# A state-space mixer over 512 tokens: from two token halves with pairs of states to one pass, state by state

### Which function is being tuned?

```python
x = x + mamba(layernorm(x))        # "mixing"
x = x + ffn(layernorm(x))          # layer 0 of the feed-forward
x = x + attention(layernorm(x))    # only the first 16 tokens of a sequence get more than a bias
x = x + ffn(layernorm(x))          # layer 1, same weights

def mamba(x):                      # d_inner 256, 16 states, 4 taps
    x_b, z = split(x @ W_in)
    xc = silu(causal_conv(x_b))
    delta_raw, B, C = split(xc @ W_xproj)
    delta = softplus(delta_raw @ W_dt + b_dt)
    # for every token t, channel d, state s
    h = exp(delta * A) * h + delta * B * xc          # a scan over tokens
    y = sum_s(h * C) + D_param * xc
    return (y * silu(z)) @ W_out

def ffn(x):                        # ternary weights, 128 -> 512 -> 512 -> 512 -> 128
    h = silu(x @ w1.T * s1) * (x @ w2.T * s2)
    h = gelu(h @ h1.T * sh1)
    h = gelu(h @ h2.T * sh2)
    return h @ w3.T * s3
```

### Which lines change?

One front of 512 tokens (`M`) replaces `M` and `N`. The mixing is one piece `X` over all 512 own tokens, with one state at a time: one input multiply of 128x1024 and two scans of 512 for states 0 to 14; the last state is scanned in halves (`A.scanh`, `B.scanh`) and multiplied with C on VectorE (`gh`). Nothing is carried between halves, so `keep` goes, as does `pa` (pair sums on GpSimd in even cores). The sums of the halves lie in banks 6 and 7, the prefix has two banks instead of three, and half `B` now has the wider set of banks in the feed-forward. Both layers of the feed-forward of `A` and `B` follow the mixing. The orders of all engines are new, and the odd core's program is one body instead of a near and a far part.

```diff
-        FM = Front(N2, x_own[:, :], (6, 7), True, ...)
-        FN = Front(N2, None, (6, 7), True, ...)
+        FM = Front(H, x_own[:, :], (6, 7), True, ...)
...
-        PREFIX_BANKS = (0, 4, 5)
-        FIRST_INPUT = bank(2).rearrange("p (s t) -> p s t", s=2)
+        PREFIX_BANKS = (4, 5)
+        def inputs(n):
+            return PS[:, 0:2, :] if n % 2 == 0 else PS[:, 2:4, :]
...
-        A = sb("A", [P, NA, DT, 2, N2])
-        U = sb("U", [P, NU, DT, 2, N2])
+        A = sb("A", [P, NA, DT, H])
+        U = sb("U", [P, NU, DT, H])
...
                     for d in range(DT):
-                        for s in range(2):
-                            n = 2 * p + s
-                            ended(act.activation(A[:, ..., d, s, :], FRONT[FRONT_OF[h]].dl[:, d, :], ACT.Exp, scale=a_neg[:, d, n:n + 1]), h)
+                        ended(act.activation(A[:, n % NA, d, :], FM.dl[:, d, :], ACT.Exp, scale=a_neg[:, d, n:n + 1]), "X")
...
-                def u(h, p):
-                    for d, to in enumerate((FIRST_INPUT, b)):
-                        ended(dve.tensor_tensor(to, dx[:, d, :].unsqueeze(1).broadcast_to([P, 2, N2]), b, ALU.mult), h)
+                def u(_, n):
+                    ended(dve.tensor_tensor(inputs(n), FM.dx[:, :, :], bank(b_bank(n)).unsqueeze(1).broadcast_to([P, DT, H]), ALU.mult), "X")
...
-                    for d, inputs in enumerate((FIRST_INPUT, b)):
-                        for s in range(2):
-                            before = carried[:, p, d, s:s + 1] if h == "B" else 0.0 if R.first else state[:, p, d, s:s + 1]
-                            ended(dve.tensor_tensor_scan(U[...], A[...], inputs[:, s, :], before, ALU.mult, ALU.add), h)
-                def keep(h, p):
-                    ended(dve.tensor_copy(carried[:, p, :, :], U[:, ..., N2 - 1]), h)
+                    for d in range(DT):
+                        ended(dve.tensor_tensor_scan(U[:, n % NU, d, :], A[:, n % NA, d, :], inputs(n)[:, d, :], before(n, d),
+                                                     ALU.mult, ALU.add), "X")
+                def scanh(h, _):
+                    for d in range(DT):
+                        first = before(n, d) if h == "A" else U[:, n % NU, d, N2 - 1:N2]
+                        ended(dve.tensor_tensor_scan(U[:, n % NU, d, X.part], A[:, n % NA, d, X.part], inputs(n)[:, d, X.part], first,
+                                                     ALU.mult, ALU.add), h)
+                def gh(h, _):
+                    u = U[:, n % NU, :, X.part]
+                    ended(dve.tensor_tensor(u, u, cs[:, n % 2, X.part].unsqueeze(1).broadcast_to([P, DT, N2]), ALU.mult), h)
...
-                    for s in range(1 if paired else 2):
-                        last = mm(py, mat("ident"), U[:, (MIX[h].before + p) % NU, :, s, :], start=(p == 0 and s == 0), ...)
+                        for half in "AB":
+                            last = mm(MIX[half].py, mat("ident"), U[:, p % NU, :, MIX[half].part], start=(p == 0), stop=False)
...
 SECOND, VectorE:
-... A.u7 A.keep6 A.scan7 C.known B.u0 A.keep7 B.scan0 B.u1 B.scan1 A.y1 B.u2 A.y0 B.scan2 B.u3 A.yz A.res B.scan3 B.u4 B.scan4
-B.u5 A.fn0 B.scan5 A.fh0 B.u6 B.scan6 A.fx0 B.u7 B.scan7 A.mu0 A.mu1 A.mu2 ... B.y1 B.y0 B.yz A.ll0 B.res ...
+... X.u12 X.scan12 X.u13 X.scan13 X.u14 P.acc14 X.scan14 X.u15 P.V15 P.acc15 A.scanh B.scanh A.gh B.gh A.y0 A.y1
+A.yz B.y0 B.y1 B.yz A.res B.res A.fn0 A.fh0 A.fx0 B.fn0 B.fh0 B.fx0 A.mu0 A.mu1 A.hi0 B.mu1 B.mu0 ...
 SECOND, ScalarE:
-... B.cc7 A.si0 A.si1 A.si2 A.si3 A.ge1 ... A.ge2 B.fs0 B.fl0 B.fr0 B.si1 B.si0 B.si3 B.si2 A.gg0 ... A.fs1 A.fl1 A.fr1 B.gg3 ...
+... X.cc15 A.fs0 B.fs0 A.fl0 A.fr0 B.fl0 B.fr0 A.si0 A.si1 B.si1 B.si0 A.si2 A.si3 B.si3 B.si2 A.gt0 ... B.gt0 B.ge0 A.gg0 ...
```

More of the change, by code:

```diff
@@ L15 @@
 DT = DI // P
-NP = NS // 2
+LAST = NS - 1
 HID = 512
@@ L85 @@
[L85 to L88, removed]
@@ L122 @@
+A.gg5 A.gg7 A.gg6 B.gg5 B.gg4 B.gg7 B.gg6
 """,
     "dve": """
[L124 to L127, removed]
@@ L132 @@
-B.mu7 B.hi6 B.hi7 B.lo6 B.lo7 B.ll4 B.ll5 B.ll6 B.ll7 A.fres1 B.fres1
+C.pick C.conv C.aneg P.norm M.norm P.bdr P.bhi P.blo C.some P.re0 P.re1 M.bhi M.bdr M.blo P.dl P.R1 P.R0 C.known P.dx M.dl M.dx
+X.u0 P.acc0 X.scan0 P.acc1 P.acc2 X.u1 X.u2 X.scan2 X.scan1 P.acc3 P.acc4 X.u3 P.acc5 X.scan3 P.V7 P.acc7 P.acc6 X.u4 X.scan4
+P.acc9 P.acc8 X.u6 X.scan6 X.u5 X.scan5 P.acc10 P.acc11 X.u7 X.scan7 X.u8 X.scan8 X.u9 X.scan9 X.u10 X.scan10 P.acc12 X.u11
+X.scan11 P.acc13 X.u12 X.scan12 X.u13 X.scan13 X.u14 P.acc14 X.scan14 X.u15 P.V15 P.acc15 A.scanh B.scanh A.gh B.gh A.y0 A.y1
@@ L393, in hybrid_kernel @@
         stored = sem("stored")
-        done = {e: {p: sem(f"{e}_{name}") for p, name in (("C", "constants"), ("P", "prefix"), ("M", "front"), ("N", "second_front"), ("A", "first_half"),
+        result = {"A": sem("first_result"), "B": sem("second_result")}
+        done = {e: {p: sem(f"{e}_{name}") for p, name in (("C", "constants"), ("P", "prefix"), ("M", "front"), ("X", "states"), ("A", "first_half"),
                                                           ("B", "second_half"), ("S", "spec"), ("T", "attention"))}
@@ L414, in hybrid_kernel, with by_role @@
         ROLES = Role(True), Role(False)
-        for name in ("A.fres1", "B.fres1"):
-            assert ROLES[0].V.after(name) == ROLES[1].V.after(name)
-        def by_role(e, k, common, first, near, second):
+        def by_role(e, k, common, first, second):
             e.wait_ge(role_in, 16)
@@ L422, in by_role @@
             common()
-            e.br_eq(is_first, 0, on_true=f"near_{k}", on_false=f"__if_{k}_true")
-            with nc.body(f"near_{k}", valid_engines=[e.engine]):
-                e.sem_inc(arrived, 1)
-                near()
-                e.br(f"__if_{k}_false")
-            for half, program in (("true", first), ("false", second)):
-                with nc.body(f"__if_{k}_{half}", valid_engines=[e.engine]):
-                    if program is first:
-                        e.sem_inc(arrived, 1)
+            e.br_eq(is_first, 0, on_true=f"second_{k}", on_false=f"first_{k}")
+            for name, program in (("second", second), ("first", first)):
+                with nc.body(f"{name}_{k}", valid_engines=[e.engine]):
+                    e.sem_inc(arrived, 1)
                     program()
@@ L511, in yz @@
                     X = MIX[h]
-                    ended(pool.tensor_tensor(X.yd[:, :, :], X.yd[:, :, :], FRONT[front].zs[:, :, :], ALU.mult), h)
+                    ended(pool.tensor_tensor(X.yd, X.yd, X.zs, ALU.mult), h)
                 def lo(q, k):
@@ L532, in wl @@
                                              WH[:, k * WPART:(k + 1) * WPART].bitcast(fp32), ALU.subtract), "C")
-                def pa(h, p):
-                    pool.wait_ge(*G.after(f"{h}.g{p}"))
-                    u = U[:, (MIX[h].before + p) % NU, :, :, :]
-                    ended(pool.tensor_tensor(u[:, :, 0, :], u[:, :, 0, :], u[:, :, 1, :], ALU.add), h)
                 def zero(_, k):
@@ L547, in V_, with g @@
                     ended(pool.tensor_tensor(EP[:, n % NE, :, :], EP[:, n % NE, :, :], FP.dx[:, :, :], ALU.mult), "P")
-                def g(h, p):
-                    pool.wait_ge(*S.after(f"{h}.cc{p}"))
-                    pool.wait_ge(*V.after(f"{h}.keep{p}" if h == "A" else f"{h}.scan{p}"))
-                    u = U[:, (MIX[h].before + p) % NU, :, :, :].rearrange("p d s t -> p d (s t)")
-                    c = cs[:, p % 2, :, :].rearrange("p s t -> p (s t)").unsqueeze(1).broadcast_to([P, DT, 2 * N2])
-                    ended(pool.tensor_tensor(u, u, c, ALU.mult), h)
+                def g(_, n):
+                    pool.wait_ge(*S.after(f"X.cc{n}"))
+                    pool.wait_ge(*V.after(f"X.scan{n}"))
+                    u = U[:, n % NU, :, :]
+                    ended(pool.tensor_tensor(u, u, cs[:, n % 2, :].unsqueeze(1).broadcast_to([P, DT, H]), ALU.mult), "X")
                 def ob(h, k):
@@ L933, in acc @@
                         e = EP[:, n % NE, d, :]
-                        ended(dve.scalar_tensor_tensor(e, e, 1.0, bank(PREFIX_BANKS[n % 3]), ALU.mult, ALU.mult,
-                                                       accum_out=state[:, n // 2, d, n % 2:n % 2 + 1]), "P")
-                def u(h, p):
-                    dve.wait_ge(*E.after(f"{h}.B{p}"))
-                    dve.wait_ge(*made(f"{FRONT_OF[h]}.dx"))
-                    if p:
-                        dve.wait_ge(*V.after(f"{h}.scan{p - 1}"))
-                    elif h == "B":
-                        dve.wait_ge(*V.after(f"A.scan{NP - 1}"))
-                    dx = FRONT[FRONT_OF[h]].dx
-                    b = bank(b_bank(MIX[h].before + p)).rearrange("p (s t) -> p s t", s=2)
-                    for d, to in enumerate((FIRST_INPUT, b)):
-                        ended(dve.tensor_tensor(to, dx[:, d, :].unsqueeze(1).broadcast_to([P, 2, N2]), b, ALU.mult), h)
@@ L950, in scan @@
-                def scan(h, p):
```

(143 more changed lines are left out.)

240 lines of the change are left out of this document (110 added, 130 removed).

### Where does the old version spend its time?

The page is one execution under the profiler, slowest core; times in us unless marked ns, Lnnn a source line. Parts: engine busy times, 40 slices in busy tenths (PEclk is TensorE's granted clock), DMA queues, the critical chain, the costliest instruction groups (busy, mean ns, idle before and its releaser), DMA issues. The chain is left out here.

```text
span 202.1 us, 2284 instructions; the slowest of 8 cores (189.2 to 202.1 us)
## 1 busy us (share of the span) xinstructions
PE 155.0 (77%) x646; PEld 104.6 (52%) x646; DVE 133.7 (66%) x283; ACT 132.3 (65%) x248; POOL 91.9 (45%) x54
## 2 busy tenths in 40 slices
PE   4899996952285344776889549879896989899993
PEld 4434642640163222652354235344586979698992
DVE  0040036679999999967999959999854814556430
ACT  2151677699999988873257405374558779797951
POOL 1009992059997894985866443544412000000000
PEclk9979995576559655559999975799999999999999
DMA  4997000000000000000000000000000000000001
GB/s 57 304 308 258 3 0 0 5 0 0 0 2 0 0 6 0 2 3 0 0 0 0 0 0 0 2 3 2 0 0 0 3 0 0 0 3 0 0 3 58
DMA packets 1976, 5.17 MB, mean 26 GB/s; under 512 B 227, under 2 KB 867, under 8 KB 1956
## 3 DMA queue, kind: packets, MB, share of 16 engines
q1 hardware_dynamic: 1956, 4.92, 8.2%
HBM read 4.66 MB, written 0.26 MB: 24 GB/s over the span
## 5 line engine op out<-in xcount | busy, mean ns | idle before, releaser
L555 POOL TENSOR_TENSOR U<-U,cs 128x1024 f32<-128x1024 f32 x16 | 37.7, 2360 | 25.6 <-DVE U L970 16.6
L547 POOL TENSOR_TENSOR EP<-EP,one_role 128x1024 f32<-128x1024 f32 x14 | 32.7, 2371 | 14.6 <-ACT EP L706 14.6
L1258 PE MATMUL PS<-U,M 128*128 128x512 f32 x64 | 32.7, 641 | 0.2 <-issue 0.2
L1258 PE MATMUL PS<-front_rounded,pick 96*128 96x256 f32 x64 | 21.4, 431 | 10.6 <-ACT cs L730 8.4
L625 ACT ACT_TABLE_LOAD x19 | 24.4, 1283 | 7.8 <-issue 4.9
L720 ACT ACTIVATE A<-front,a_neg 128x256 f32<-128x256 f32 x64 | 26.9, 498 | 3.2 <-DVE U L970 3.2
L730 ACT ACTIVATE cs<-PS 128x512 f32<-128x512 f32 x16 | 9.5, 592 | 24.5 <-PE PS L1258 22.4
L1258 PEld LDWEIGHTS PS<-front_rounded,pick 96*128 96x128 f32 x64 | 14.0, 249 | 21.6 <-issue 20.7
L1258 PE MATMUL PS<-fa,WH 128*128 128x256 f32 x160 | 22.9, 291 | 1.6 <-DVE fa_t L1044 1.1
L1258 PE MATMUL PS<-front,M 128*128 128x256 f32 (+2 forms) x32 | 14.7, 577 | 10.5 <-ACT front L670 5.0
L970 DVE TENSOR_TENSOR_SCAN U<-A,state,PS 128x256 f32<-128x256 f32 x32 | 21.3, 726 | 2.1 <-issue 1.9
(11 more groups left out here) (115 smaller groups left out, 219.7 us busy)
## 6 DMA issues: line engine op xcount, KB each, us to landing
U<-fmats SPq DMA_DIRECT2D x4, 640.0 KB, 10.5
M<-mats SPq DMA_DIRECT2D x1, 704.0 KB, 12.6
M<-mats SPq DMA_DIRECT2D x1, 360.0 KB, 6.8
x_extra<-extra SPq DMA_DIRECT2D x1, 256.0 KB, 4.6
x_own<-own SPq DMA_DIRECT2D x1, 256.0 KB, 4.6
outT<-EP SPq DMA_DIRECT2D x2, 128.0 KB, 1.8
w_in<-w_x SPq DMA_DIRECT2D x1, 128.0 KB, 4.4
t_rep<-rep SPq DMA_DIRECT2D x1, 128.0 KB, 12.0
```

What stands on the lines that cost most here:

```text
L547: ended(pool.tensor_tensor(EP[:, n % NE, :, :], EP[:, n % NE, :, :], FP.dx[:, :, :], ALU.mult), "P")
L555: ended(pool.tensor_tensor(u, u, c, ALU.mult), h)
L1258: return te.matmul(out, w, x, start=start, stop=stop, **kw)
```

### How fast was the old version?

| | |
|---|---|
| time, median of 3 runs | 204.84 us (204.18 to 205.99) |
| profiled execution, slowest core | 202.1 us (cores 189.2 to 202.1) |
| even cores (first tokens) | 189.2, 189.2, 194.2, 193.5 us |
| odd cores (last tokens) | 199.4, 202.1, 201.0, 200.3 us |
| TensorE busy | 155.0 us (77%) |
| VectorE busy | 133.7 us (66%) |
| ScalarE busy | 132.3 us (65%) |
| GpSimd busy | 91.9 us (45%) |

### What was expected?

Second-half cores were summed as slowest: VectorE paces their mixing, then mostly TensorE the feed-forward. Scans end near 133 us, feed-forward starts near 144 and takes some 58, perhaps 1 us more for the clock: 205.5 us, range 199 to 211.

### Faster or slower?

New time over old: 1.0748, so slower.

| | before | after |
|---|---|---|
| time, median | 205.25 us (204.18 to 205.99) | 219.59 us (219.46 to 220.99) |
| ratio to before | | 1.0748, 95% interval 1.0688 to 1.0809 |
| profiled execution, slowest core | 202.1 us (core 3, odd) | 217.7 us (core 2, even) |
| even cores in it | 189.2 to 194.2 us | 215.3 to 217.7 us |
| odd cores in it | 199.4 to 202.1 us | 199.7 to 206.2 us |

The account below looks back on a forecast made before the run.

Parts of the forecast that it names:

- the first-half cores have 8 us of slack: Even cores, whole span: they were taken to have 8 us to spare and were left out of the sum.
- The pace of the mixing: VectorE in the mixing: about 3.7 us a state instead of 4.18, or 4.0 without the copy; 6.5 us saved over sixteen.
- The chain between the last scan and the feed-forward: Sum, y, gating, projection, residual and norm of both halves after the last scan: about 12 us, TensorE nearly idle.
- The feed-forward: After the chain, mostly TensorE: starts near 144 us, some 58 us instead of 64, uninterrupted by the second half's chain.
- its first products would run at the lower clock: TensorE at the feed-forward's start, after the idle chain: granted clock may be lower, costing 1 us more.
- The wide front: Front of 512 tokens before the first state, half formerly under the mixing: about 3 us later.
- the sum took 12 us off: Mixing on VectorE: 6.5 us by pace and 6.5 us of closing operations and wait saved, 1.2 us of C multiplies added.
- one wait of 2.17 us: VectorE wait among the first half's closing operations: leaves the mixing with about 4 us of work, 6.5 us together.
- the case for 200 us: Front's delay hides behind prefix sums, fewer function-table loads shrink feed-forward a further 5 us; faster by over 1%: 0.33.

### Why was the prediction wrong?

The prediction was 205.5 us, in a range of 199 to 211, and the kernel took 219.59 us. The main cause is in the half of the cores that the prediction left out of its sum: the even cores, with the first tokens and the attention, lost the work that had been hidden beside their mixing, and became the slowest. In the mean of the profiled executions they grew by 25.1 us, from 191.5 to 216.6, while the odd cores, which it did sum, grew from 200.7 to 204.2 us.

**The step that failed: "the first-half cores have 8 us of slack".** The prediction summed the odd cores alone and let the others (the even ones, up to 194.2 us against 202.1) off with this sentence. The slack was true of the kernel before and was used as if the change could cost those cores no more than 8 us; they lost 25.1. They run the same new front and the same new mixing, and they have the attention's serial chain behind it. What they lost, and what shows it:

- *A front of 512 tokens before the first scan.* Half of it used to run beside the mixing. The old kernel, with nothing changed but its second front put ahead of all mixing, starts its mixing 9.8 us later, at 50.0 us, and its even cores take 5.8 to 7.6 us longer. The changed kernel, with the even cores' instructions put directly behind the branch, starts at 50.2 us.
- *A program that lies far from the branch.* The change also laid the even cores' instructions behind the whole program of the odd ones; before, only a short first part of it (7 steps on ScalarE, 40 on TensorE) lay between. ScalarE's first instruction on core 0 came at 7.43 us with no wait shown, instead of 2.67. Exchanging the two bodies alone brought it back to 2.57, the even cores' mean from 216.5 to 211.7 us and the kernel from 219.59 to 216.45 us, ratio to the old one 1.0515 instead of 1.0748. The prediction had no term for it. The Trainium skill's page "Runtime: NRT & Kernel Launch" says under "Instruction fetch mechanics" that fetch runs ahead only sequentially and that a taken branch to a far target must first fetch its page. The trace agrees as far as it reaches: the idle time is put down to issue, and it went with the layout.
- *The closing chain of both halves in the open.* The feed-forward's first products used to start 4 us after the last scan; now they start 13 us after it (core 0: 109.4 and 113.5 us, then 126.2 and 139.3). From the last scan to the attention's result the even cores take 57.1 us instead of 52.7. The old kernel, with its first half's layer 0 held until the second half was ready, takes 56.9. So the 9 us were worth some 4.
- *Both halves abreast at the second layer.* From the attention's result to the end it is 34.3 us instead of 27.7. Before, one half entered layer 1 at 158.0 us on core 0, ahead of the attention's result, and the other at 166.2, so that TensorE had one half's products while VectorE and ScalarE made the other's. Now they enter at 183.7 and 186.8 us and wait together. Two stretches of ten us of core 0 before, and the two that answer to them after; the column behind the length is TensorE's busy time:

```profile
155.00:165.00 10.00, 8.12 (x48) 6.41 (x48) 8.55 (x30) 6.28 (x12) 0.00 (x0) 1.00 0.01 2
165.00:175.00 10.00, 9.35 (x80) 9.16 (x79) 5.82 (x18) 8.79 (x17) 0.00 (x0) 1.00 0.00 0
```
```profile
175.00:185.00 10.00, 7.53 (x37) 5.45 (x35) 5.25 (x19) 7.61 (x13) 0.00 (x0) 1.00 0.00 0
185.00:195.00 10.00, 5.58 (x42) 5.00 (x41) 7.82 (x23) 7.00 (x12) 0.00 (x0) 1.00 0.00 1
```

  In these 20 us TensorE is busy for 13.1 us instead of 17.5. Counted from the attention's result itself, in the 12 us behind it TensorE is busy for 7.0 us on each even core, where it was 10.9 on three of them before and 11.5 on the one at the lower clock. So about 4 us of the 6.6 lost are there. This is read from the traces; no run isolated it, and where the rest goes stays open.

The second front ahead and layer 0 held, both in the old kernel, gave the even cores 11.6 us (193.3 to 204.9) and the kernel 208.90 us, ratio 1.0225. With the 4.8 us of the layout that is 16.4 of the 23 us by which the even cores' means over several executions differ (193.3 to 216.5). The rest is mostly the last point: behind the attention's result the old kernel with the two edits of order takes 29.6 us, part of them at a granted clock of 0.73 to 0.75, and the changed one 34.3.

**What held, on the odd cores.** The pace of the mixing was put at 3.7 us a state and is 3.68 where no other work stands between (the prediction's two sums for its worth, 0.48 and 0.3 us on each of sixteen, are 7.7 and 4.8 us; its 6.5 lies between them). The chain between the last scan and the feed-forward was put at about 12 us and is 11.1 (136.0 to 147.1 on core 3). The feed-forward was put at 58 us and takes 57.6 (147.1 to 204.7). That its first products would run at the lower clock, for 1 us more, came about on some of the cores. On core 3 the granted clock was 0.57 to 0.58 within the chain, from 137 to 141 us, that is mostly the lower of the two levels (1.2 and 2.4 GHz), and 1.00 again from 141 us, ahead of the first products. On cores 1 and 5 it was 0.80 from 145 to 150 us and 0.86 from 150 to 155; their feed-forward started at the same 147.1 us and ended 1.5 and 1.3 us later.

**A term that was mis-sized.** The wide front was put at 3 us of delay. The first multiply comes 10.8 us later on core 3 (42.9 to 53.7). From there to the end of the last scan it is 82.3 us instead of 99.0, which is 16.7 us shorter, where the sum took 12 us off; so only 3 us of the miss are left at the end of the scans, 136.0 instead of 133. The two errors partly cancelled. The extra 5 us are idle time: between these two moments VectorE is busy for 80.7 us instead of 90.5 and idle for 1.6 instead of 8.5, and of that idle time the sum had counted one wait of 2.17 us. The delay didn't hide behind the prefix sums, as the case for 200 us had it: all 32 accumulations of the prefix (20.2 us) stand behind the first multiply, as before.

**The way to the other side.** The other case was 200 us, through a feed-forward 5 us shorter by fewer function-table loads. The loads did become fewer, on the odd cores 8 instead of 19 (10.3 us instead of 24.4), on core 0 31 instead of 36 (39.8 us instead of 46.2), but the feed-forward of core 3 still took the 57.6 us that the sum without this gain had.

**Where the expected gain of the mixing went on the even cores.** By pace it should have shrunk by 6.5 us; it lasts 71.9 instead of 70.9 us in the mean. On core 0 four roundings of 64 tokens (VectorE) took 4.7 us, beside GpSimd's multiply by C; their mean is 1214 ns where one had taken 190 in the kernel before. Another 4 us are waits of VectorE between the states that were 1.4 us before. This too is read from the traces.

### What carries over to other kernels?

Where cores run different programs, sum each of them: the slack of the faster kind is a bound on what it may lose and says nothing of what it will lose. Before halves are merged into one pass, write down what ran beside the first half and where it will stand; here a front of 10 us, a closing chain of 9 us (worth 4) and the stagger between the halves all mattered once nothing ran beside them, and a pace that was 12% better didn't pay for them. A change in the layout of branch bodies is a change in time: it moved 3 us of the kernel with no operation changed.

### What did the runs show of the hardware that was not expected?

**A branch over a long body costs microseconds at the start.** In the changed kernel ScalarE's first instruction came at 7.43, 6.40, 6.00 and 6.36 us on the four even cores, and at 2.57 at the latest with the two bodies exchanged; the odd cores' then came at 6.85 to 7.86 us instead of 2.62. On core 0 TensorE's step behind the warm-up came at 8.60 us instead of 6.37, with 2.05 us of idle time in front of it put down to issue. Exchanging the bodies alone changed the even cores' mean by 4.8 us.

**A cast on VectorE can take as long as GpSimd's operation beside it.** Timeline of VectorE on core 0 after, then GpSimd's in the same stretch, then such a cast in the kernel before:

```profile
84.60 2.31 DVE L1026 CAST one_role_rounded<-one_role 128x64 fp32r<-128x64 f32 x2
```
```profile
84.41 2.35 POOL L525 TENSOR_TENSOR U<-U,cs 128x1024 f32<-128x1024 f32 x1 [4.06 <-DVE U L927]
```
```profile
75.42 0.19 DVE L1049 CAST one_role_rounded<-one_role 128x64 fp32r<-128x64 f32 x1
```

Both casts are done at 86.9 us, just behind GpSimd's multiply (86.8). GpSimd was idle beside the cast of the kernel before. The Trainium skill's page "SBUF — State Buffer" states under "Who interferes with whom" that casts can take the port pair that VectorE shares with GpSimd, and that whoever comes second waits for the whole instruction. The trace agrees: GpSimd had begun 0.19 us sooner. On core 0 the four such casts took 4.7 us instead of some 0.8 (four of 0.19), so it cost about 4 us of the mixing there; no run took it away.

**The granted clock fell in a stretch of dense products, before the change too.** On core 0 after it was 0.85 from 155 to 165 us and 0.81 from 165 to 175 us, with TensorE busy for 8.6 and 10.0 us of ten. The kernel before held 1.00 on core 0 from 95 us to 185, but its core 4, with the same program, had 0.71 from 165 to 175 us with TensorE busy for 9.5. So the fall is not the change's own. What it costs shows there: in the 12 us behind the attention's result core 4 had 0.75 where core 0 had 1.00, and from that result to the end it took 29.5 us instead of 27.2. What the fall ahead of the attention's result costs the changed kernel isn't shown; its stretch from the last scan to that result, 57.1 us, is as long as in the old kernel with its second front ahead and its layer 0 held (57.0).
